# Cross-attention and FFN: the FFN's shift as stationary operand of wide products, another order of the first loads, and warming products at the start only

### Which function is being tuned?

```
x = x + mlstm(layernorm(x), ctx, ctx)      # 8 heads of 64, gates from 3*512 inputs, output normalised, * ln_scale
h = layernorm(layernorm(x)) * ln_gamma + ln_beta
y = silu(h @ w1 + fc1_bias)                # w1 = (fc1_q - 128) * fc1_scales, 512 x 2048, groups of 128 rows
z = y @ w2 + fc2_bias                      # w2 = (fc2_q - 128) * fc2_scales, 2048 x 512
x = x + layernorm(x) + 0.5 * z             # the FFN's residual is its normalised input
```

### What was edited?

- The shift: for each of the four 512-wide column groups of w1, four products take beta (`bhl`, 128x128 with beta's halves in 32 columns per group k and zeros elsewhere, laid in `yhi`) as the stationary side and 512 columns of w1 as the moving side; ScalarE copies the sum out, TensorE turns it with four transposes, VectorE reduces and adds to `b1c`. The four rounds begin at position 13 of slots 1 to 4 (`shift_due`). w1 is dequantized one slot later (`W1_SLOT`).
- The first five pairs of chunk loads are the first on SyncE's queue; the weights and constants that stood before and between them are issued by ScalarE.
- The products at every position from slot 0 on are gone. Eight 512-wide products (`warm`) stand ahead of the transposes of the gate weights, and one at every fourth position of slots -4 and -3.
- `FIRST` and `FIRST_GATE` get other positions.

```diff
--- before.py
+++ after.py
@@ -44,19 +44,20 @@
 }
 
 FIRST = {
-    "h": 16, "upd": 18, "hT": 36, "inter": 10, "arg": 6, "score": 14, "exp": 9, "hn": 33, "r": 31, "hhi": 39,
-    "hlo": 39, "hint": 10, "weigh": 10, "hout": 18, "state": 21, "h_stats": 22, "hs": 22, "x1": 25, "o_stats": 25,
-    "coef": 26, "norm": 21, "h_rstd": 23, "kg": 19, "decay": 8, "mask": 9, "v_in": 5, "x_res": 16, "res": 32,
-    "b2": 29,
+    "h": 16, "upd": 18, "hT": 36, "inter": 8, "arg": 5, "score": 12, "exp": 9, "hn": 33, "r": 31, "hhi": 37,
+    "hlo": 39, "hint": 17, "weigh": 10, "hout": 18, "state": 22, "h_stats": 22, "hs": 24, "x1": 25, "o_stats": 25,
+    "coef": 27, "norm": 23, "h_rstd": 24, "kg": 17, "decay": 4, "mask": 9, "v_in": 5, "x_res": 16, "res": 28,
+    "b2": 33,
 }
 FIRST_GATE = {
-    "G1": -13, "G1_act": -10, "G2": -10, "G2_act": -10, "lf": -7, "cum": -4, "gmax": -2, "nm": -5, "side_a": -2,
-    "side_b": 1, "side_c": 3, "exps": 2, "fl": 1, "rside": 4, "ET": 3, "fac": 6,
+    "G1": -13, "G1_act": -10, "G2": -10, "G2_act": -9, "lf": -5, "cum": -4, "gmax": -2, "nm": -4, "side_a": -1,
+    "side_b": -1, "side_c": 3, "exps": 2, "fl": 1, "rside": 6, "ET": 5, "fac": 3,
 }
 FIRSTS = 4
 
 
-W1_SLOT, W2_POS, SHIFT_SLOT = 0, 74, 4
+W1_SLOT, W2_POS, SHIFT_POS = 1, 74, 3
+WARM = 8
 
 LAGP = 92
 LAG2 = 9
@@ -155,7 +156,6 @@
         bcol3 = sb("bcol3", [P, 3])
         gcol = sb("gcol", [P, KT])
         bcol = sb("bcol", [P, KT])
-        bhl = sb("bhl", [P, KT, 2], F32R)
         b1c = sb("b1c", [P, NJ])
         s1c = sb("s1c", [P, KT * NJ])
         small = sb("small", [P, 7])
@@ -176,6 +176,7 @@
         gates = sb("gates", [P, KT, P])
         rside = sb("rside", [P, NH, P], F32R)
 
+        bhl = yhi[:, 0, :].rearrange("p (k r) -> p k r", r=P)
         gwraw = [t[0:2 * NH, :] for t in (vhalf, hx, hn)]
         s1raw = ybuf[0:KT * NJ, 0, 0:P]
         part = gates[:, :, :].rearrange("p g t -> p (g t)")
@@ -201,7 +202,8 @@
 
         c_zero, c_ident, c_gwT, c_ready = sem("c_zero"), sem("c_ident"), sem("c_gwT"), sem("c_ready")
         c_gcopy, c_wg, c_dve, c_bias = sem("c_gcopy"), sem("c_wg"), sem("c_dve"), sem("c_bias")
-        c_bhl, c_bpsum, c_b1, c_var = sem("c_bhl"), sem("c_bpsum"), sem("c_b1"), sem("c_var")
+        c_bhl, c_b1, c_var, c_warm = sem("c_bhl"), sem("c_b1"), sem("c_var"), sem("c_warm")
+        sh_psum, sh_evac, sh_turned = sem("sh_psum"), sem("sh_evac"), sem("sh_turned")
         w_one, w_raw, w_hi, w_lo = sem("w_one"), sem("w_raw"), sem("w_hi"), sem("w_lo")
 
         names = ("x_mv x_eps rstd qn_ready qT_psum qT_ready kT_psum kT_ready "
@@ -309,6 +311,11 @@
             i, k = divmod(POS * s + pos - shift - W2_POS, 5)
             return (i,) if k == 0 and 0 <= i < NJ else ()
 
+        def shift_due(s, pos, after):
+
+            q, at = divmod(POS * (s - W1_SLOT) + pos - 10 - SHIFT_POS - after, POS)
+            return q if at == 0 and 0 <= q < KT else -1
+
         def stage1(i):
             return early_x[:, 1, i % KT, :]
 
@@ -317,26 +324,7 @@
 
         @block.sync
         def _(sp):
-            for n, (wt, p0) in enumerate(((igate_w, 0), (fgate_w, NH))):
-                for e in range(2):
-                    for part_ in range(3):
-                        sp.dma_start(gwraw[part_][p0 + e * PR:p0 + e * PR + PR, :],
-                                     wt.rearrange("(r e) k -> e r k", e=2)[e][:, part_ * D:(part_ + 1) * D]
-                                     ).then_inc(l_gw, 16)
-            sp.dma_start(s1raw, s1.rearrange("k (j p) -> (k j) p", p=P)).then_inc(l_s1c, 16)
-            for t in range(2):
-                sp.dma_start(x_of(t), xf[rows(t), :]).then_inc(l_ex[t], 16)
-                sp.dma_start(c_of(t), cf[rows(t), :]).then_inc(l_ec[t], 16)
-            for q, gb in enumerate((igate_b, fgate_b)):
-                sp.dma_start(gbraw[:, q, :],
-                             gb.rearrange("(o h) -> o h", o=1).broadcast_to([P, NH])).then_inc(l_const, 16)
-            sp.dma_start(lnsc[:, :], ln_scale.rearrange("(o d) -> o d", o=1).broadcast_to([P, D])).then_inc(l_const, 16)
-            sp.dma_start(b2h[:, :], b2.rearrange("(o d) -> o d", o=1).broadcast_to([P, D])).then_inc(l_const, 16)
-            sp.dma_start(gcol[:, :], gamma.rearrange("(k p) -> p k", p=P), allow_slow_non_contiguous=True).then_inc(l_bias, 16)
-            sp.dma_start(bcol[:, :], beta.rearrange("(k p) -> p k", p=P), allow_slow_non_contiguous=True).then_inc(l_bias, 16)
-            sp.dma_start(b1c[:, :], b1.rearrange("(k p) -> p k", p=P), allow_slow_non_contiguous=True).then_inc(l_bias, 16)
-
-            for t in range(2, EARLY):
+            for t in range(EARLY):
                 sp.dma_start(x_of(t), xf[rows(t), :]).then_inc(l_ex[t], 16)
                 sp.dma_start(c_of(t), cf[rows(t), :]).then_inc(l_ec[t], 16)
 
@@ -499,6 +487,21 @@
 
         @block.scalar
         def _(act):
+            for n, (wt, p0) in enumerate(((igate_w, 0), (fgate_w, NH))):
+                for e in range(2):
+                    for part_ in range(3):
+                        act.dma_start(gwraw[part_][p0 + e * PR:p0 + e * PR + PR, :],
+                                      wt.rearrange("(r e) k -> e r k", e=2)[e][:, part_ * D:(part_ + 1) * D]
+                                      ).then_inc(l_gw, 16)
+            act.dma_start(s1raw, s1.rearrange("k (j p) -> (k j) p", p=P)).then_inc(l_s1c, 16)
+            for q, gb in enumerate((igate_b, fgate_b)):
+                act.dma_start(gbraw[:, q, :],
+                              gb.rearrange("(o h) -> o h", o=1).broadcast_to([P, NH])).then_inc(l_const, 16)
+            act.dma_start(lnsc[:, :], ln_scale.rearrange("(o d) -> o d", o=1).broadcast_to([P, D])).then_inc(l_const, 16)
+            act.dma_start(b2h[:, :], b2.rearrange("(o d) -> o d", o=1).broadcast_to([P, D])).then_inc(l_const, 16)
+            act.dma_start(gcol[:, :], gamma.rearrange("(k p) -> p k", p=P), allow_slow_non_contiguous=True).then_inc(l_bias, 16)
+            act.dma_start(bcol[:, :], beta.rearrange("(k p) -> p k", p=P), allow_slow_non_contiguous=True).then_inc(l_bias, 16)
+            act.dma_start(b1c[:, :], b1.rearrange("(k p) -> p k", p=P), allow_slow_non_contiguous=True).then_inc(l_bias, 16)
             act.wait_ge(c_gwT, 1)
             act.activation(wg[:, 0:KT, 0:2 * NH], bankA[:, 0:KT * 2 * NH].rearrange("p (k h) -> p k h", h=2 * NH),
                            ACT.Copy, scale=8.0).then_inc(c_gcopy, 1)
@@ -516,7 +519,7 @@
                         wait(act, fc1_part, 4 * u + 1)
                         wait(act, ylo_ready, u - 1)
                         if u == 0:
-                            act.wait_ge(c_b1, 1)
+                            act.wait_ge(c_b1, KT)
                         act.activation(ybuf[:, u % 2, :], ypsum[0][:, :], ACT.Identity, bias=b1c[:, j:j + 1],
                                        scale=s1c[:, j:j + 1]).then_inc(part_act, 1)
                     if pos % 4 == 1 and is_unit(u - 1):
@@ -566,8 +569,16 @@
                         k, cols = w1_pieces[i]
                         act.wait_ge(l_q1[i % KT], 16 * (i // KT + 1))
                         act.activation(w1[:, k, cols], stage1(i).bitcast(I32), ACT.Copy, bias=-128.0).then_inc(w_one, 1)
+                    q = shift_due(s, pos, 2)
+                    if q >= 0:
+                        act.wait_ge(sh_psum, q + 1)
+                        if q > 1:
+                            act.wait_ge(sh_turned, q - 1)
+                        act.activation(ybuf[:, q % 2, :], zpsum[q][:, :], ACT.Copy).then_inc(sh_evac, 1)
                     for i in w2_due(s, pos, 1):
                         act.wait_ge(w_raw, i + 1)
+                        if i == NJ - 1:
+                            wait(act, fc1_part, 1)
                         act.activation(w2h[:, i, :], stage2(i, 1), ACT.Copy).then_inc(w_hi, 1)
                     n = gate_due("G1_act", s, pos)
                     if n >= 0:
@@ -657,6 +668,8 @@
             dve.tensor_scalar(cmask[:, 2:3], cmask[:, 1:2], -1.0, None, ALU.mult)
             dve.tensor_scalar(cmask[:, 6:7], cmask[:, 3:4], -1.0, None, ALU.mult)
             dve.drain().then_inc(c_dve, 1)
+            dve.tensor_copy(w2h[:, NJ - 1, :].rearrange("p (k t) -> p k t", t=P),
+                            idt.unsqueeze(1).broadcast_to([P, KT, P])).then_inc(c_warm, 1)
             m_a, m_m, m_mneg, m_loneg = (cmask[:, k:k + 1] for k in (0, 1, 2, 6))
             dve.wait_ge(c_var, 1)
             x_stats(0)
@@ -683,22 +696,32 @@
             def shift_halves():
 
                 dve.wait_ge(l_bias, 48)
-                dve.tensor_copy(bhl[:, :, 0], bcol[:, :])
+                dve.tensor_scalar(yhi[:, 0, :], w2h[:, NJ - 1, :].bitcast(F32), 0.0, None, ALU.mult)
                 dve.drain()
-                dve.tensor_tensor(bhl[:, :, 1], bcol[:, :], bhl[:, :, 0].bitcast(F32), ALU.subtract
-                                  ).then_inc(c_bhl, 1)
-
-            def shift_bias():
-
```

(74 more changed lines are left out.)

### What did one profiled run look like?

One profiled execution on the slowest core, in us unless ns is written; L12 is line 12 of the kernel. 1 busy time (PEld: TensorE's weight loads), 2 busy tenths in 40 slices (PEclk: granted clock), 3 DMA queues, 4 the chain that ended last, 5 costly groups with the idle time before them and its releaser, 6 DMA issues.

```text
span 1863.5 us, 31206 instructions
## 1 busy us (share of the span) xinstructions
PE 1770.4 (95%) x10853; PEld 1379.4 (74%) x10853; DVE 1417.7 (76%) x2845; ACT 1160.1 (62%) x2004; POOL 1103.2 (59%) x994
## 2 busy tenths in 40 slices
PE   5788899999999999999999999999999999999998
PEld 4676677777767777777777777777777877777776
DVE  3568887878877887887778788778878878777754
ACT  4436666667666666766666676666667566666554
POOL 1337675666656566555656656566665666656554
PEclk9869999999999999999999999999999999999999
DMA  5423331221212122131212213122121312211110
GB/s 156 125 78 116 96 99 45 80 80 46 85 55 83 52 80 69 40 102 57 74 58 79 70 40 103 46 71 71 52 97 41 102 46 63 68 55 60 40 45 24
DMA packets 100030, 132.74 MB, mean 71 GB/s; under 512 B 11440, under 2 KB 44272, under 8 KB 99872
## 3 DMA queue, kind: packets, MB, share of 16 engines
q1 hardware_dynamic: 99872, 130.73, 22.3%
HBM read 97.14 MB, written 33.55 MB: 70 GB/s over the span
## 4 chain that ended last, share of the span: by engine, by line
PE 74%; DVE 10%; ACT 4%; POOL 4%; issue 4%; DVEq 3%; SPq 0%; DMA 0%; POOLq 0%; ACTq 0%
PE zpsum L941 29%; PE ypsum L926 23%; PE bank L1094 6%; PE bank L1081 3%; PE bank L1055 3%; PE bank L1069 2%; PE bank L996 2%; PE bank L1029 2%; POOL ybuf L452 1%; POOL ylo L435 1%; DVE ybuf L708 1%; DVE ybuf L719 1%; DVEq L861 1%; PE bank L1020 1%; PE bank L980 1%
## 5 line engine op out<-in xcount | busy, mean ns | idle before, releaser
L435 POOL TENSOR_TENSOR ylo<-ybuf,yhi 128x512 fp32r<-128x512 f32 x256 | 329.9, 1289 | 422.4 <-ACT yhi L534 422.4
L926 PE MATMUL ypsum<-hhi,w 128*128 128x512 f32 x1024 | 448.8, 438 | 43.5 <-DVE vhalf L708 25.4
L941 PE MATMUL zpsum<-w2h,yhi 128*128 128x512 f32 x1024 | 402.1, 393 | 4.3 <-POOL ylo L435 4.1
L926 PE MATMUL ypsum<-hlo,w 128*128 128x512 f32 x1024 | 403.0, 394 | 0.0
L941 PE MATMUL zpsum<-w2l,yhi 128*128 128x512 f32 x1024 | 401.7, 392 | 0.0
L941 PE MATMUL zpsum<-w2h,ylo 128*128 128x512 f32 x1024 | 400.8, 391 | 0.0
L520 ACT ACTIVATE ybuf<-ypsum,b1c,s1c 128x512 f32<-128x512 f32 x256 | 198.4, 775 | 263.4 <-PE ypsum L926 164.7
L452 POOL TENSOR_TENSOR ybuf<-ybuf,vhalf 128x512 f32<-128x512 f32 x256 | 331.4, 1294 | 18.4 <-DVE vhalf L708 13.1
L926 PEld LDWEIGHTS ypsum<-hhi,w 128*128 128x128 f32 x1024 | 192.5, 188 | 147.9 <-issue 33.0
L708 DVE SCALAR_TENSOR_TENSOR ybuf<-ypsum,s1c,ybuf 128x512 f32<-128x512 f32 x256 | 190.9, 746 | 130.2 <-PE ypsum L926 75.4
L530 ACT ACTIVATE vhalf<-ypsum,s1c 128x512 f32<-128x512 f32 x256 | 174.9, 683 | 132.7 <-PE ypsum L926 131.9
(11 more groups left out here) (153 smaller groups left out, 2699.0 us busy)
## 6 DMA issues: line engine op xcount, KB each, us to landing
vaug<-in_ctx_dram SPq DMA_DIRECT2D x64, 256.0 KB, 3.2
xres<-in_x_dram SPq DMA_DIRECT2D x64, 256.0 KB, 2.6
resid_scratch<-xres SPq DMA_DIRECT2D x64, 256.0 KB, 2.0
rin<-resid_scratch SPq DMA_DIRECT2D x64, 256.0 KB, 4.4
out_dram<-rin SPq DMA_DIRECT2D x64, 256.0 KB, 2.1
xin<-in_x_dram SPq DMA_DIRECT2D x60, 256.0 KB, 2.7
cin<-in_ctx_dram SPq DMA_DIRECT2D x60, 256.0 KB, 2.7
early_x<-in_L_ffn_fc_q_dram SPq DMA_DIRECT2D x16, 256.0 KB, 3.2
```

Source lines behind the costliest of these rows:

```text
L435: pool.tensor_tensor(ylo[:, (u - 1) % YD, :], ybuf[:, (u - 1) % 2, :], yhi[:, (u - 1) % YD, :].bitcast(F32), ALU.subtract).then_inc(ylo_re ...
L926: last = pe.matmul(ypsum[k % 2][:, :], w1[:, k, j * P:(j + 1) * P], ht[:, n % 2, k, :], start=ht is hhi, stop=ht is hlo)
L941: last = pe.matmul(zpsum[m][:, :], yt, wt[:, j, :], start=j == 0 and wt is w2h and yt.tensor is yhi[:, 0, :].tensor, stop=j == NJ - 1 and ...
```

### How fast was the old version?

| | |
|---|---|
| median of 3 runs | 1865.49 us (1864.18 to 1868.22) |
| profiled execution | 1865.22 us, span 1863.5 us |
| TensorE (PE) busy | 1770.4 us, 95% |
| VectorE (DVE) busy | 1417.7 us, 76% |
| ScalarE (ACT) busy | 1160.1 us, 62% |
| GpSimd (POOL) busy | 1103.2 us, 59% |
| chain that ended last, by engine | PE 74%, DVE 10%, ACT 4%, POOL 4% |
| PE busy, 300 to 1000 us | 678.27 of 700 us |
| PE busy, 60 to 100 us | 29.81 of 40 us |

### What was predicted before the run?

TensorE was taken as almost full from about 300 us, so gains come from the opening's chain of waits. Shift 6, clock-keeping products 6, head 2, warming 2, less 2 for clock: about 14 us off, 1851.5 us, range 1839 to 1862.

### What happened to the run time?

The edit hardly moved the run time (-0.39%).

The changed kernel takes 1859.43 us (median of 11 runs, 1858.27 to 1862.0) against 1865.49 us: ratio 0.9961, 95% interval 0.9949 to 0.9973. By the medians that is 6.06 us; the ratio is not that of the two medians, and by it the gain is 7.3 us. The profiled execution took 1859.04 us, its span 1857.3 us. TensorE is busy for 1747.9 us (94%) instead of 1770.4 us, and every part of the change acts ahead of the first FFN product.

A forecast was written before the change was run, and what follows sets the result against it.

The forecast's parts named there:

- the gain lies ahead of the first FFN product: Opening before 143.24 us: what starts earlier there should end earlier by about as much, since TensorE is full afterwards.
- The shift was booked with 6 us off: Opening chain: 11.8 us of narrow products go; wide products (8 us at most) and transposes (4) come, half on the chain.
- booked with 4 us off: Clock-keeping products in the opening: half of their 12.7 us on the chain, 6 us off, against 2 us back for clock.
- 2 us of clock: Opening without clock-keeping products: the clock may fall, value products take 3.68 instead of 2.01 us; 2 us back on balance.
- the strongest way to the other side: Opening: TensorE at low clock, five slots lose some 4 us each, warming delays gate transposes: 1871 us; slower had chance 0.10.
- The head was booked with 2 us off: Head: a 5.48 us early-row wait goes, against more shift preparation on the vector engine and shared gate-weight transfers: 2 us off.
- The warming products were booked with 2 us off: First gate products at the head: warming speeds them up, 2 us off.

### Why the prediction had the direction and the range, but about twice the gain

The forecast was 1851.5 us, 14 us off, in a range of 1839 to 1862; measured were 1859.43 us, 6.06 us off by the medians and 7.3 us by the ratio. The main cause of the gain is the shift's new form together with the new position tables: these two alone, in the kernel before with its loads and clock-keeping products unchanged, took 1856.08 us, ratio 0.9944 (0.9926 to 0.9961). That is all of the change's gain. The other three parts together (loads, clock-keeping products, warming products) added nothing that the timing shows. That the total came out within the range is in part luck: two steps of the sum were wrong, and one was worth more than was booked.

1. That the gain lies ahead of the first FFN product, and that TensorE passes it on to the end, held in the main. Over eleven kernels, whose spans differ by 23 us, the span less the start of the first FFN product stays within 1716.6 to 1720.6 us. But this rest goes with the form of the shift: 1720.3 to 1720.6 us in the four kernels with the narrow products, 1716.6 to 1719.2 in the seven with the wide ones. So 1 to 4 us are gained behind that place, which the prediction did not have; their cause stays open.

2. The shift was booked with 6 us off: 11.8 us of narrow products out of the chain, half of some 12 us of wide products and transposes back in. These sizes were about right. Wide products and transposes take 10.3 us, and the wide ones hold 2.5% of the first 240 us of the changed kernel's chain, 6.0 us. With shift and tables alone the first FFN product came 5.71 us earlier, and the time fell by 1 - 0.9944 = 0.0056, 10.4 us; most of the difference is the gain behind that place. What the prediction missed is the condition: it did not look at the positions at all. The new shift with the old position tables gained nothing (ratio 1.0005, 0.9994 to 1.0016). Its wide products, at position 13, wait for ScalarE to dequantize w1, and the score products (queries times keys), which the old tables have at position 14, stand behind them: from the value products (attention weights times values) of the third chunk to those of the fourth it took 28.71 us instead of 19.83. With the new tables, which put score at position 12, that stretch took 19.35 us. The tables alone gained nothing (1.0013, 1.0003 to 1.0024), and the changed kernel with the old tables took 1878.16 us: neither part pays without the other. That it is the place of score, and not another entry of the tables, is read from the traces; no run moved that entry alone.

3. The clock-keeping products, one small product at every position from slot 0 on, were booked with 4 us off, 6 us of their own time against 2 us of clock. That step failed: the price of the clock was too small. Taken out of the kernel before, with nothing else changed, they left it at 1873.27 us, 8.4 us slower (ratio 1.0045, 1.0030 to 1.0059). Each set of value products of chunks 2 to 5 took 3.67 us there, against 2.00 to 3.68 us before, and the score products 2.08 us, against 1.16 us in the first four slots before. What the prediction called the strongest way to the other side, 1871 us, is about what this part does by itself.

   In the changed kernel the same removal is worth nothing: with them put back the ratio was 0.9966 (0.9950 to 0.9983), without them 0.9961 (0.9949 to 0.9973). The four wide products per slot, which in the new order stand close ahead of the transposes and value products, seem to do what the clock-keeping products did. In the trace of the changed kernel the value products of chunk 1, which have no wide products ahead of them, take 3.67 us, those of chunks 2 to 5, which have, 2.00 us; with the narrow shift put back all five sets take 3.67 us and the kernel 1875.78 us. But this is not shown to be the cause: no run put wide products into a slot without the shift, and with the old order of the loads, where the wide products stand at the same positions, the sets of chunks 3 to 5 took 2.51 to 3.67 us, and the kernel, at 1854.42 us, was no slower for it.

   The Trainium skill, page "TensorE: Matmul & The Clock Gate", section "What's actually happening", says that the low level is the default and recent activity releases it, between two levels only. The two commonest lengths of one set of value products, 3.67 and 2.00 us, agree with two levels; sets between them (2.23 to 3.61 us) occur too, and a switch within the set would give them.

4. The head was booked with 2 us off for the rows that arrive earlier. That step had the wrong sign at the head. The first gate products (queries and keys times the gate weights) start 6.51 us later (30.12 against 23.61 us). The gate weights, which were alone in the queue at first, now share the transfers with the rows (first transposes at 10.85 instead of 6.28 us); ScalarE, which has to copy the turned weights out, issues transfers until 12.94 us; and VectorE waits 3.72 us for the last constant, the FFN's bias, before it may normalise the second chunk. The prediction saw the shared transfers and the shift preparation as a cost, but didn't follow the constants, of which VectorE's program needs the last one just there. With that wait and the preparation moved three slots back the gate products started at 25.47 us; with all loads in the old order at 23.65 us, and the time was 1854.42 us, ratio 0.9947 (0.9928 to 0.9966). So the rows' early arrival, for which a 5.48 us wait for a row was to go, was worth nothing on balance. Of the 6.5 us only 2.8 us reach the first FFN product. By the ratios 2.6 us are lost, by the spans 4.8 us, and the intervals of the two kernels overlap, so that the size of this loss in the time stays open; its sign at the head is plain in the trace.

   The Trainium skill, page "DMA: Bandwidth & Descriptors", section "Issuing engines are not separate DMA queues", says that transfers issued from different engines run on the same DMA engines and interleave. The trace agrees: the twelve small transfers of the gate weights, issued from the start on a queue of their own, were waited for until 10.85 us instead of 6.28 us, though the last of them was issued only 0.35 us later (4.93 against 4.58 us).

5. The warming products were booked with 2 us off. At their own place that held: the first gate products take 1.97 instead of 3.69 us in the chain, and of the eleven kernels all six with warming products have the shorter length there and all five without them the longer. They end 2.71 us before the gate weights arrive, so that they delay nothing here. No run takes them out alone, so what they are worth in the time is not shown.

Along three of the runs the sum of 14 us can be set beside what was measured. Shift and tables gave 10.4 us where 6 were booked. With the clock-keeping products taken out and the warming products put in, the loads still in the old order, it was 9.9 us in all (ratio 0.9947): minus 0.5 us where 4 + 2 were booked. With the new order of the loads it was 7.3 us: minus 2.6 us where 2 were booked. Only the first of these three differences is clear of the intervals.

### What carries over to other kernels?

In a program whose engines run in a fixed order, a product's cost is not only its length but what stands behind it: before a new product is put into a slot, look at what it waits for and which product of the critical chain comes next on that engine. In an order of first loads, look up which wait each small transfer ends: here the gate weights and the last constant of a list came later beside the large transfers, and the first gate products started 6.51 us later. Idle-time products are to be judged by the length of the products after them, with and without, and again whenever the work around them changes.

### What did the runs show of the hardware that was not expected?

- The recorded granted clock does not always go with the speed of the products. In the run with only the clock-keeping products taken out it reads 0.93 from 30 to 104 us, while each set of value products took 3.67 us, the length that they have in stretches at 0.50. Two other executions of that kernel, equally slow (1873.75 and 1873.27 us against 1872.7 in the profile), record 0.965 and 0.966 over the whole span instead of 0.983. In the kernel before it reads 1.00 in the first 40 us, where four transposes took 1.09 us, against 0.63 us at 47.83 us. The length of a product that recurs seems the better witness here.
- A busy TensorE did not have the higher level: from 110 to 120 us the kernel before has it busy for all 10 us, with the narrow products among others, at a granted clock of 0.50.
- Issuing 20 transfers kept ScalarE from its first instruction until 12.94 us, the last issue alone for 2.78 us, and the 1.28 us load of its function table, which lay at 0.80 us before, came only then.

The two sets of four transposes in the kernel before, at 9.99 and 47.83 us:

```profile
9.99 1.09 PE L974 MATMUL bank<-ident,cin 128*128 128x128 f32 x4 [1.99 <-DVE wg L664]
...
47.83 0.63 PE L974 MATMUL bank<-ident,cin 128*128 128x128 f32 x4 [0.85 <-DVE dmat L728]
```
